# Gate/up weights of a fused attention-FFN kernel: 20 of 64 chunks also kept in DRAM as bf16 and reloaded from there for three of four row groups

### Which function is being tuned?

```python
def reference(x, weight, bias, decay_value, w_gate, w_up, w_down):
    # x (4, 4096, 2048) f32; w_gate, w_up (2048, 8192); w_down (8192, 2048)
    u = layernorm(x)
    # Wr[i,j] = w0[i] * d0**(j-i), Wc[i,j] = w1[j] * d1**(j-i), for j >= i
    x = x + layernorm(u @ (Wr + Wc) + bias)
    v = layernorm(x)
    h = silu(v @ w_gate) * (v @ w_up)
    h = keep_2_largest_of_4(h)            # by absolute value
    return x + layernorm(h @ w_down)
```

### Which lines change?

Loads 4 to 23 (chunks 4 to 23, loaded for group 0) are also copied by Pool from the buffer in SBUF to a DRAM tensor `guc` in bf16. For groups 1 to 3 these chunks are loaded from `guc` by SyncE's queue without a cast (60 of 96 first-wave loads); chunks 0 to 3 are still cast each time. Pool's first nine loads no longer start together: loads 2 to 8 each wait for a step of attention, and Pool first waits for all four x tiles. `w1b` and `bb` are loaded after x tile 0. The casts of `wd` come seven at a time behind every fourth load. In `plan()`, the assumed time of an x load goes from 6 to 12 us, the first x tiles are assumed later, and after the first slot a transpose is placed only 5 us after its input is ready (0.5 before) and a ScalarE step 1 us after (0.5 before).

```diff
@@ -33,6 +33,8 @@
 LOADS = [4 * sp + r for g in range(NG) for sp in range(K0) for r in range(4)] + \
         [4 * sp + r for sp in range(K0, NSP) for r in range(4)]
 NL = len(LOADS)
+NL0 = 4 * K0
+NG0 = 4
 NLW = 4 * K0 * NG
 NWP = 6
 NE = 3
@@ -52,9 +54,14 @@
 PREV = [max([m for m in range(n) if BUF[m] == BUF[n]], default=-1) for n in range(NL)]
 
 
+def cast_on_way(n):
+    return n < NL0 or n >= NLW or LOADS[n] < NG0
+
+
 def landed(n):
 
-    return 32 * sum(BUF[m] == BUF[n] for m in range(n + 1))
+    return (32 if cast_on_way(n) else 16) * sum(
+        BUF[m] == BUF[n] and cast_on_way(m) == cast_on_way(n) for m in range(n + 1))
 
 
 
@@ -64,7 +71,8 @@
 
 US = {C0: 2.4, SC0: 4.5, SC1: 4.5, MW: 2.4, MB: 2.4, TT: 2.5, YY: 2.7, F1: 2.6, F2: 3.3,
       F3: 2.2, R2: 3.4, V1: 3.7, V2: 2.3, CV: 2.0, TR: 1.7}
-CHUNK, SILU, HMUL, MASK, LOAD = 6.93, 0.95, 0.75, 7.0, 6.0
+CHUNK, SILU, HMUL, MASK, LOAD = 6.93, 0.95, 0.75, 7.0, 12.0
+LATE = 5.0
 
 
 def plan():
@@ -72,7 +80,7 @@
 
 
     vec, sca, ten = ([[] for _ in range(NSLOT)] for _ in range(3))
-    end, x_in, chunk, silu, hmul = {}, {i: 6.0 + 4.0 * i for i in range(4)}, {}, {}, {}
+    end, x_in, chunk, silu, hmul = {}, {i: 10.0 + 4.0 * i for i in range(4)}, {}, {}, {}
     nxt = [0] * 15
 
     def at(i, k):
@@ -103,7 +111,7 @@
             free = qp < 3 or hmul.get(qp - 3, 1e9) <= t
             has_v = sp or qp % 4 or at(4 * g + 3, CV) <= t
             i = nxt[TR]
-            if i < NT and ready(i, TR) + 0.5 <= t and (free or not has_v):
+            if i < NT and ready(i, TR) + (LATE if qp else 0.5) <= t and (free or not has_v):
                 tp = give(ten, qp, i, TR, t)
             elif free and has_v:
                 tp = chunk[qp] = t + CHUNK
@@ -111,7 +119,7 @@
             else:
                 tp += 0.1
         elif t == ta:
-            todo = [k for k in ACTS if nxt[k] < NT and ready(nxt[k], k) + 0.5 <= t]
+            todo = [k for k in ACTS if nxt[k] < NT and ready(nxt[k], k) + (1.0 if qp else 0.5) <= t]
             if chunk.get(qa, 1e9) <= t and (qa < 2 or hmul.get(qa - 2, 1e9) <= t):
                 ta = silu[qa] = t + SILU
                 qa += 1
@@ -177,6 +185,7 @@
     cpk_d = nc.dram_tensor("cpk", [128, 8], F32, kind="ExternalInput").ap()
     eye_d = nc.dram_tensor("eye", [128, 128], BF16, kind="ExternalInput").ap()
     out_d = nc.dram_tensor("out", [R, D], F32, kind="ExternalOutput").ap()
+    guc_d = nc.dram_tensor("guc", [4 * K0, 128, KT * 256], BF16, kind="Internal").ap()
     wdc_d = nc.dram_tensor("wdc", [2, NSC, 128, 8 * HD], BF16, kind="Internal").ap()
     hs_d = nc.dram_tensor("hsd", [NG, NSP, 128, 4 * G], BF16, kind="Internal").ap()
     y_d = nc.dram_tensor("yd", [R, D], F32, kind="Internal").ap()
@@ -266,9 +275,12 @@
 
         d_c = sem("d_c")
         d_eye = sem("d_eye")
+        d_c0 = sem("d_c0")
         d_cg = sem("d_cg")
         d_x = [sem(f"d_x{i}") for i in range(4)]
         d_y = [sem(f"d_y{i}") for i in range(4)]
+        d_gc = [sem(f"d_gc{i}") for i in range(NL0)]
+        d_w = [sem(f"d_w{i}") for i in range(NWP)]
         d_wg = [sem(f"d_wg{i}") for i in range(NWP + NE)]
         d_hs = [sem(f"d_hs{i}") for i in range(3)]
         d_wc = [sem(f"d_wc{i}") for i in range(2 * NSC)]
@@ -336,6 +348,15 @@
             load_x(2)
             load_x(3)
 
+            def load_w(n):
+
+                y.wait_ge(d_gc[LOADS[n]], 16)
+                if NG0 <= PREV[n] < NL0:
+                    y.wait_ge(d_gc[PREV[n]], 16)
+                y.wait_ge(s_gu, LAST[PREV[n]] + 1)
+                y.dma_start(out=wpk[BUF[n]][:, :],
+                            in_=guc_d[LOADS[n], :, :]).then_inc(d_w[BUF[n]], 16)
+
             def store_h(u):
                 g, sp = UNITS[u]
                 y.wait_ge(s_hs, u + 1)
@@ -382,6 +403,9 @@
             for u in range(NU):
                 for r in range(4):
                     q = 4 * u + r
+                    n = q + NWP - 1
+                    if NL0 <= n < NLW and not cast_on_way(n):
+                        load_w(n)
                     for i in range(4, NT):
                         if Y_AT[i] == q:
                             store_y(i)
@@ -423,10 +447,11 @@
 
         @block.gpsimd
         def _(p):
-            p.dma_start(out=w0b[:, :], in_=w0b_d[:, :]).then_inc(d_cg, 16)
+            p.dma_start(out=w0b[:, :], in_=w0b_d[:, :]).then_inc(d_c0, 16)
+            p.wait_ge(d_x[0], 16)
             p.dma_start(out=w1b[:, :], in_=w1b_d[:, :]).then_inc(d_cg, 16)
             p.dma_start(out=bb[:, :], in_=bb_d[:, :]).then_inc(d_cg, 16)
-            for i in range(2):
+            for i in range(1, 4):
                 p.wait_ge(d_x[i], 16)
             HB = KT * 128
 
@@ -442,20 +467,36 @@
                 c = LOADS[n]
                 if PREV[n] >= 0:
                     p.wait_ge(s_gu, LAST[PREV[n]] + 1)
+                    if NG0 <= PREV[n] < NL0:
+                        p.wait_ge(d_gc[PREV[n]], 16)
                 for q in range(2):
                     p.dma_start(out=wpk[BUF[n]][:, q * HB:(q + 1) * HB],
                                 in_=gu_d[c, :, q * HB:(q + 1) * HB]
                                 ).then_inc(d_wg[BUF[n]], 16)
 
+
+            def keep_w(n):
+
+                p.wait_ge(d_wg[BUF[n]], landed(n))
+                p.dma_start(out=guc_d[n, :, :],
+                            in_=wpk[BUF[n]][:, :]).then_inc(d_gc[n], 16)
+
             for m in range(NLW):
-                load_w(m)
+                if 2 <= m < NWP + NE:
+
+                    p.wait_ge(s_att, 3 * (m - 1))
+                if cast_on_way(m):
+                    load_w(m)
+                if NG0 <= m - 1 < NL0:
+                    keep_w(m - 1)
             n = 0
             for m in range(NLW, NL):
                 load_w(m)
-                for _ in range(2):
-                    if n < 8 * NSC:
-                        cast_wd(n)
-                        n += 1
+                if m % 4 == 3:
+                    for _ in range(7):
+                        if n < 8 * NSC:
+                            cast_wd(n)
+                            n += 1
             assert n == 8 * NSC, n
 
             def load_y(i):
@@ -508,7 +549,7 @@
                         transposes(i)
                     n = load_of(u, r)
                     wp = wpk[BUF[n]]
-                    t.wait_ge(d_wg[BUF[n]], landed(n))
+                    t.wait_ge((d_wg if cast_on_way(n) else d_w)[BUF[n]], landed(n))
                     if sp == 0 and r == 0:
                         t.wait_ge(s_vcp, 8 * (g + 1))
                     if q >= 3:
@@ -579,7 +620,7 @@
                 a0 = 6 * i
                 if step == C0:
                     if i == 0:
-                        v.wait_ge(d_cg, 48)
+                        v.wait_ge(d_c0, 16)
                     v.wait_ge(s_u, i + 1)
                     if i:
                         v.wait_ge(s_att, a0)
@@ -599,6 +640,8 @@
                                          u_[:, :], 0.0, ALU.mult,
                                          ALU.add).then_inc(s_att, 1)
                 elif step == MW:
+                    if i == 0:
+                        v.wait_ge(d_cg, 32)
                     v.wait_ge(s_att, a0 + 3)
                     v.tensor_tensor(S1[:, :], S1[:, :], w1b[:, :],
                                     ALU.mult).then_inc(s_att, 1)
@@ -765,8 +808,13 @@
 
             def copy_v(i):
 
+                if i == 2 * NG:
+
+                    s.wait_ge(d_gc[NWP], 16)
+                    s.wait_ge(d_gc[NWP + 1], 16)
                 if i == 3 * NG:
 
+                    s.wait_ge(d_gc[NWP + 2], 16)
                     s.wait_ge(d_y[3], 16)
                 for b in range(2):
                     s.wait_ge(s_tr, 2 * i + b + 1)
```

### What does the profiler show before the change?

How to read it: one execution, slowest core, us unless ns; L and a number is a source line. 1 busy time by engine, 2 the same in 40 slices (tenths; PEclk the granted TensorE clock), 3 DMA queues, 4 the chain that set the end, 5 groups by cost and what they waited for, 6 DMA issues and landing times.

```text
span 2892.8 us, 30990 instructions; the slowest of 8 cores (2877.9 to 2892.8 us)
## 1 busy us (share of the span) xinstructions
PE 2691.3 (93%) x12544; PEld 1225.9 (42%) x12544; DVE 944.6 (33%) x1058; ACT 572.5 (20%) x812; POOL 198.9 (7%) x374
## 2 busy tenths in 40 slices
PE   0298889999997999999999999999999999999997
PEld 0143434444443444444444444444444444444443
DVE  6887777622322322323323233232001001001002
ACT  5776566500000000000000000000001001001002
POOL 1011111111120101101101000000000000000000
PEclk9999999999998999999999999999999999999999
DMA  9589999999999549458468444234757657657732
GB/s 193 120 161 185 200 185 190 184 167 175 168 167 138 81 82 137 67 88 126 70 96 115 75 73 77 48 110 145 277 203 250 229 201 252 232 196 245 256 146 88
DMA packets 85885, 448.23 MB, mean 155 GB/s; under 512 B 9456, under 2 KB 9456, under 8 KB 69488
## 3 DMA queue, kind: packets, MB, share of 16 engines
q0 software_dynamic: 53280, 210.26, 46.1%
q1 hardware_dynamic: 32464, 235.98, 23.0%
HBM read 556.83 MB, written 100.66 MB: 227 GB/s over the span
## 4 chain that ended last, share of the span: by engine, by line
PE 80%; DMA 9%; ACT 5%; DVE 3%; issue 2%; another core or an unknown queue 0%; ACTq 0%; DVEq 0%; SPq 0%; POOL 0%; POOLq 0%
PE ps L542 30%; PE ps L519 25%; PE ps L522 25%; DMA xt<-x 4%; DMA yd<-xt 3%; ACT junk L702 2%; DMA wpk<-gu 1%; DVE xt L618 1%; ACT junk L700 1%; DVE S L598 0%; DMA dvb<-dv 0%; ACT L788 0%; DVE S L592 0%; ACT L720 0%; ACT sg L788 0%
## 5 line engine op out<-in xcount | busy, mean ns | idle before, releaser
L519 PE MATMUL ps<-vT,wpk 128*128 128x512 bf16 x4096 | 1561.5, 381 | 23.6 <-DMA wpk<-gu 15.2
L522 PE MATMUL ps<-vT,wpk 128*128 128x512 bf16 x4096 | 1560.7, 381 | 0.0
L542 PE MATMUL ps<-wdb,hsb 128*128 128x512 bf16 x4096 | 884.2, 379 | 0.0
L519 PEld LDWEIGHTS ps<-vT,wpk 128*128 128x128 bf16 x4096 | 402.7, 98 | 513.2 <-issue 36.5
L522 PEld LDWEIGHTS ps<-vT,wpk 128*128 128x128 bf16 x4096 | 402.6, 98 | 486.5 <-issue 9.2
L542 PEld LDWEIGHTS ps<-wdb,hsb 128*128 128x128 bf16 x4096 | 400.8, 98 | 483.3
L633 DVE TENSOR_TENSOR h<-sg,ps 128x512 bf16<-128x512 f32 x256 | 175.5, 686 | 1058.7 <-ACT sg L788 1056.3
L788 ACT ACTIVATE sg<-ps 128x512 f32<-128x512 f32 x256 | 152.1, 596 | 1320.2 <-PE ps L522 1319.8
L834 DVE BATCH_NORM_STATS2 st6z<-zb 128x6 f32<-128x512 f32 x64 | 43.1, 689 | 688.3 <-ACT zb L816 688.3
L446 POOL DMA_DIRECT2D wpk<-gu x272 | 144.6, 541 | 1684.3 <-PE ps L522 1663.3
L816 ACT COPY zb<-ps 128x512 f32<-128x512 f32 x64 | 37.0, 583 | 711.9 <-PE ps L542 711.9
(11 more groups left out here) (56 smaller groups left out, 732.3 us busy)
## 6 DMA issues: line engine op xcount, KB each, us to landing
wpk<-gu POOLq DMA_DIRECT2D x272, 512.0 KB, 17.1
wdb<-wdc SPq DMA_DIRECT2D x64, 2048.0 KB, 9.7
hsd<-h SPq DMA_DIRECT2D x64, 512.0 KB, 10.2
wdc<-wd POOLq DMA_DIRECT2D x64, 512.0 KB, 36.1
hsb<-hsd SPq DMA_DIRECT2D x32, 1024.0 KB, 12.6
xt<-x SPq DMA_DIRECT2D x16, 1024.0 KB, 12.9
yd<-xt SPq DMA_DIRECT2D x16, 1024.0 KB, 11.3
yb<-yd POOLq DMA_DIRECT2D x16, 1024.0 KB, 19.8
```

The costliest lines, as they stand in the source:

```text
L519: t.matmul(gp[q % 3], wp[:, 256 * k:256 * k + 128], mv, start=(k == 0), stop=(k == KT - 1), skip_group_check=True)
L522: mm = t.matmul(pp[q % 3], wp[:, 256 * k + 128:256 * k + 256], mv, start=(k == 0), stop=(k == KT - 1), skip_group_check=True)
L542: mm = t.matmul(z, hsb[sc][:, c * G + rt * 128:c * G + rt * 128 + 128], wdb[n % NWB][:, c * HD + q * 512:c * HD + q * 512 + 512], start=(s ...
```

### How fast was the old version?

| | |
|---|---|
| time, median of 3 runs | 2894.55 us (2892.43 to 2900.49) |
| the profiled execution's own time | 2894.3 us |
| its span on the slowest core | 2892.8 us (cores: 2877.9 to 2892.8) |
| TensorE (PE) busy | 2691.3 us, 93% |
| VectorE (DVE), ScalarE (ACT) busy | 944.6 us, 572.5 us |
| Pool's DMA queue (q0) | 210.26 MB, 46.1% of 16 engines' span |
| SyncE's DMA queue (q1) | 235.98 MB, 23.0% |
| HBM read, written | 556.83 MB, 100.66 MB |

### Faster or slower?

The kernel now needs 0.6% less time.

The kernel with the change takes 2876.28 us (median; the kernel before in the same comparison 2897.56 us). The ratio is 0.994, 95% interval 0.9921 to 0.9959: 0.4 to 0.8% faster. In some executions the cores of one die run at a lower granted clock and take longer: the ratios and their intervals leave these executions out, the medians in us are over all of them, and every row is read on a core without it.

A forecast was written before the change was run, and what follows sets the result against it. TensorE, busy 2691.3 of 2892.8 us, was taken as the bound, leaving only idle time and low clock to win. Gains of about 15, 25, 15.2 and 8 us (63), less 20 us starved, gave 43 us less: 2851 us, range 2805 to 2905.

The forecast's parts named there:

- 20 us of starved TensorE from the copies: First group: twenty 1 MB copies, 5.5 us each, 110 us in all, mostly fitting into start and buffer slack; 20 us charged.
- The rival that the forecast named: First group: copies in Pool's queue delay cast loads, sixteen chunks take 11 not 7 us, 64 us lost, 2925 us; slower 0.13.
- about 25 us less waiting for vst, h and vT, by later transposes and by lighter traffic: Middle waits: transposes 5 us after input and x loads meeting less traffic take about 25 of 45 us.
- the first chunk 15 us earlier, by the later loads and the plan: Start: later loads and a plan with slower x loads bring TensorE's first chunk, at 133.6 us, forward about 15 us.
- the 15.2 us of waits for weights near 850 to 950 us vanish: Near 850 to 950 us: spread wd casts and an idler DMA at 800 us remove 15.2 us of weight waits.
- 8 us back as clock: TensorE's granted clock, 0.93 from 200 to 450 us: about 8 us come back.
- the net of 43 us: Whole kernel: 63 us of gains against 20 us of starved TensorE, 43 us less, 2851 us.

### Why was the prediction right in its direction and wrong in its size?

The plan is the fixed order of work that `plan()` works out from assumed times; "new plan" means its four changed constants. The runs separate the parts, as ratios to the kernel before:

| | plan of before | new plan |
|---|---|---|
| new start order and wd casts, all loads cast | 0.9926 (0.9897 to 0.9955) | 0.9822 (0.9805 to 0.9838) |
| the same with twenty copies and loads from them | 1.0027 (1.0017 to 1.0038) | 0.9940 (0.9921 to 0.9959): the change |

With the new constants alone, and nothing else changed, the ratio was about 0.991 (one execution, no interval).

**Main cause.** The gain comes from the parts beside the copies, and the copies, after which the change is named, give most of it back. Without them the kernel takes 2837.95 us, 1.8% less than before; with them 0.6% less. They lengthen TensorE's waits for weights in the profiled executions from 17.9 to 45.9 us on the slowest core (8.6 to 17.9 against 36.9 to 45.9 us over all cores), delay the first chunk by 4.5 us (125.67 to 130.16 us), and raise TensorE's busy time by 9.3 us (2677.2 to 2686.5 us), as the mean granted clock from 250 to 300 us falls from 1.00 to 0.86. That is 28.0 + 4.5 + 9.3 = 41.8 us; other waits behind the first chunk fall from 5.2 to 2.9 us, which leaves 39.5 us, and the spans differ by 39.2 us (2834.7 and 2873.9 us). With the old plan the copies cost about as much (1.0027 against 0.9926), but by another way: of the 20.1 us between the spans 6.9 us are a later first chunk, 5.5 us waits for `h` (the product behind the silu), 4.9 us waits for weights and 2.5 us TensorE's busy time. That fits a TensorE whose waits for `vst` leave the loads time to land.

Step by step:

- **Forecast: 20 us of starved TensorE from the copies.** This term was mis-sized, and it is the one that failed most: with the copies TensorE waits 45.9 us for weights, all between 200 and 400 us. From 250 to 350 us it got through 8 chunks, 12.5 us each, where the kernel before took 9.0 us (128 and 178 matmuls of a line that runs 16 for each chunk). The rival that the forecast named, 11 instead of 7 us for sixteen chunks, was close in this pace; its sum was not right, as 64 us lost with 15.2 us and a few won gives some 2940 us and not 2925. The forecast had priced a copy at 5.5 us and the twenty at 110 us, and then let "most" disappear in the start and in the nine buffers without doing the sum for the stretch where they fall. It could have been done: of the 20 copies, 15 lie between 150 and 340 us. The forecast took the DMA there as busy at 0.76 to 0.90; over the whole stretch it was 0.91 before the change (0.98 from 150 to 200 us, 1.02 from 300 to 350 us), so some 17 us of 190 were free, and with the new plan and no copies 0.99, so 2 us; 15 copies at 5.5 us want 82 us, and even at the rate worked out below (HBM bytes at 311 GB/s, 3.4 us a copy) 51 us. At least 34 us had to come out of other transfers. Ten copies instead of twenty, with five in that stretch, took 2842.94 us and left 18.4 us of such waits: what costs is the number of copies in the saturated stretch. The last 15.5 of the 45.9 us lie behind 340 us, where the last copy had been issued and the loads from the copies began; how much of them is due to either was not separated.
- **Forecast: about 25 us less waiting for vst, h and vT, by later transposes and by lighter traffic.** `vst` is the normalized tile that TensorE transposes into `vT`. The waits fell further, from 43.5 to 2.9 us for vst and h behind the first chunk. The reason was half wrong. The old kernel with only the new constants, at full traffic, had 1.4 us of waits for vst; copies with the old plan left 37.1 us, and the change without copies and with the old plan 36.8 us. The plan did it alone, and lighter traffic was not needed: the fixed order puts a transpose, and the ScalarE work behind a late x tile, later than chunks that can run. Whether lighter traffic would help too stays open: in the run with copies and the old plan 33.9 of the 37.1 us lie before 420 us, and the traffic gets lighter only from about there on.
- **Forecast: the first chunk 15 us earlier, by the later loads and the plan.** It came 3.5 us earlier. The forecast read ScalarE's 9.70 and 6.55 us of idle time as lost, but VectorE, the slower of the two in this stage, was idle for only 5.03 us at that point. Tile 3 left VectorE 7.46 us earlier, and 3.92 us of that went to a wait of ScalarE for x tile 6. Without copies ScalarE did not wait for that tile, and the first chunk started at 125.67 us, 8 us earlier than before, so the copies took over half of this term as well. The later loads brought little of it: with the new constants alone the chunk started at 125.1 us, with the new start order and the old plan at 131.9 us (133.6 us before).
- **Forecast: the 15.2 us of waits for weights near 850 to 950 us vanish.** Right. They are also gone with the old plan and all loads cast, and they stay with the new constants alone (16.6 us, 800 to 900 us). So the new order of the wd casts, with the start order the only other thing changed, did it; loads from the copies were not needed.
- **Forecast: 8 us back as clock.** TensorE's busy time fell by 4.8 us (2691.3 to 2686.5 us). Without the copies it fell by 14.1 us.

The sum by measured terms is 3.5 + (43.5 - 2.9) + 15.2 + 4.8 - 45.9 = 18.2 us, where the spans differ by 18.9 us. The list of gains and losses held, though the reasons given for some did not; the net of 43 us failed because the start was taken 11.5 us too high and the starving 25.9 us too low, and the clock 3.2 us too high, with 15.6 us won back in the middle.

**Why the copies bring nothing.** They halve the bytes read by 60 loads of groups 1 to 3: the DMA share from 600 to 700 us falls from 1.03 to 0.66. But there TensorE was busy for all 100 us already with cast loads. There a share of 1.03 cost TensorE nothing, as the loads still landed in time, and relieving it won nothing. The one place behind the first group where loads did bind, once the waits for vst were gone, was worth 17.9 us in the kernel without copies, between 350 and 550 us. Ten copies were enough to remove these waits, and they brought 18.4 us of new ones before 350 us: no gain either.

**Bytes or queue order.** With each copy issued three loads behind instead of one, the ratio was 0.995 (0.9934 to 0.9966) and TensorE waited 42.0 us for weights: Pool's wait for each load before its copy is not the cause. What is left is the work of the DMA engines, which can be counted for 150 to 340 us. A cast load reads two bytes of HBM for each one that q0 lists, as the totals show: with 60 cast loads replaced by loads of bf16, the HBM reads fell from 556.83 to 493.92 MB, by 1.05 MB for each load of 1.05 MB. A copy writes one byte for each listed: twenty of them raised the HBM writes by 20.97 MB. Estimates from the rows:

| | cast loads read | copies | q1 | HBM GB/s | DMA share |
|---|---|---|---|---|---|
| before | 41.4 MB | 0 | 13.7 MB | 290 | 0.91 |
| change without copies | 43.6 MB | 0 | 15.4 MB | 310 | 0.99 |
| ten copies | 39.0 MB | 5.2 MB | 17.9 MB | 327 | 1.03 |
| the change | 30.4 MB | 15.7 MB | 13.1 MB | 311 | 1.02 |

Saturated, the stretch moves 59 to 62 MB. With all copies it moves the same 59 MB as without: 15.7 MB of copies pushed out 13.2 MB of cast reads and 2.3 MB of the SyncE queue's traffic. That bytes of HBM are the right measure is argued from this, not shown; with ten copies the total is 5% higher. The Trainium skill (DMA: Bandwidth & Descriptors, "Where 436 GB/s comes from") gives about 358 GB/s as the share of HBM of each core. The estimates of 310 to 327 GB/s here lie below that, while all 16 DMA engines of the core are occupied; whether the memory or the engines bind was not separated.

What was not tried: the same copies made later, in the second group. All its loads would then be cast, and without copies the DMA share there was already 1.02 to 1.03 (350 to 500 us), with most of the 17.9 us of waits in that group. The low share of the change in that stretch (0.73) is not free room for it.

### What carries over to other kernels?

Before DMA work is added to save later DMA work, do two sums from the windows: the free share of the very stretch into which the new transfers fall, and the idle time of the bottleneck engine in the stretch that gets relieved. Here the first had about 17 of 190 us for 51 us of copies, and the second held nothing to win. Do the first sum for the kernel as the rest of the change leaves it: once TensorE no longer waited for its transposes, the free share was 2 us and no longer 17. When a change bundles a schedule with a transfer trick, time each alone: four constants in the planner carried the gain in the attention stage, and dropping the copies was worth twice the whole measured gain.

### What did the runs show of the hardware?

- At a DMA share of 0.99 to 1.03, the slowest core moved an estimated 310 to 327 GB/s of HBM traffic from 150 to 340 us, with all eight cores running: 310 with casting loads and no copies, 327 with ten copies from SBUF, 311 with twenty.
- The granted clock did not follow the idle time alone. In the kernel before, TensorE had worked at 1.00 (2.4 GHz) until one wait of 5.6 us for vst; when it resumed, the clock was 0.50 (1.2 GHz) for some 6 us, then 1.00 again (first two rows; the last three columns are granted clock, DMA share and GB/s). That window of 50 us had 5.65 us idle and a mean clock of 0.93. In the kernel without copies five waits of at most 3.1 us made 8.88 us idle in a window of 50 us, and it kept 1.00 (last row). With the copies, 16.6 us idle from 250 to 300 us, in waits of up to 7.3 us, went with a mean of 0.86.

```profile
200.00:215.00 15.00, 15.00 (x71) 6.73 (x69) 13.10 (x15) 14.28 (x20) 1.06 (x2) 1.00 0.24 41
221.00:226.00 5.00, 5.00 (x24) 2.77 (x25) 4.89 (x4) 3.96 (x4) 0.00 (x0) 0.50 1.01 220
...
350.00:400.00 50.00, 41.12 (x212) 18.94 (x210) 44.30 (x35) 37.56 (x48) 6.41 (x12) 1.00 1.02 202
```
